# A kernel of four layers: two normalisations moved to ScalarE, a wait moved to its readers, clearings cut up

## Chip, core, metric

One core of a Trainium2 chip runs the whole program in one launch. The metric is device time in microseconds, the median of several executions. The times of single instructions come from one profiled execution.

## The reference

2048 tokens (16 sequences of 128) of 256 numbers pass through four layers, each `x = x + layer(normalised x)`, where the normalisation takes the mean off a token's 256 numbers and divides by the root of variance + 1e-5.

```python
x = x + _L0_xattn_ref(16, 128, 256, time_decay, time_first, _layernorm(x), ctx)   # a decaying recurrence over time
x = x + _L0_ffn_ref(_layernorm(x), Wq, keys, e_down, e_up)                        # product keys: top 8 of 2048 experts
x = x + _L1_xattn_ref(_layernorm(x), ctx, Wq, bq, Wkv, bkv, Wp, bp)               # 16 heads, q, k, v rounded to 8 bits
x = x + _L1_ffn_ref(_layernorm(x), gate_w, shared_gate_w, w13, w2, ...)           # 60 experts, top 4, one shared
```

In the attention layer the queries are `x @ Wq + bq`, and each head's 16 numbers are divided by a scale, the largest magnitude over 127, and rounded. In the last layer a router of 60 logits and one shared gate, `x @ gate_w.T`, picks the four experts of a token.

## The kernel before

The tokens lie in 16 tiles of 128 x 256 (`resid`). Each layer is a stage, and a stage is one or more blocks. In a block every engine has its own queue in the order written; between two blocks is a barrier of all engines. Engines wait for each other on counting semaphores. `link` makes an engine wait for its own last instruction before the next.

The blocks around the change, in order of time:

- The second block of the product keys (`stage_product_keys`, from L632). Beside its own work it projects the keys of the attention: per tile ScalarE copies the turned rows into one of two staging buffers (L762) and issues their store to memory itself (L765). At its end ScalarE waits until all 16 stores have landed (L766 and L767), so the barrier waits too.
- The query block (`stage_attention`, L882 to L993). SyncE loads the query weights and bias, the values, two late weights, the keys of the first pair (four loads, L874), and then stores each tile's turned queries (L895). GpSimd clears `qrows`, where 48 of each head's 64 columns are data and 16 are padding, and `vh` (each 2048 numbers of 16 bits per partition, L905, L907), and then per tile writes the rounded queries three times side by side (L913). VectorE finishes the statistics (`norm_statistics`, L74), normalises two tiles (`norm_tile`, L101), and then per tile normalises tile i + 2 and makes the rounded queries of tile i (L951 to L957). ScalarE takes a root (L94), and per tile copies the transposed tile out of PSUM (L927) and, three tiles behind, the turned rows (L920). TensorE first runs 40 matmuls on nothing (`keep_busy`, L70), then per tile transposes tile i (L110), projects tile i - 1 (L979) and turns the rows of tile i - 3 (L967).
- The attention blocks, not touched.
- The router block (first block of `stage_experts`, L1384). VectorE finishes the statistics and normalises all 16 tiles into `d_xn_all` (L1416), then takes each tile's logits, its largest 8 and their places (L1420 to L1423). ScalarE copies the transposed tiles out (L1407). TensorE transposes a tile (L1440), multiplies the one before it with the gates (L1448) and runs two idle matmuls.

In `work`, row 2 is the reciprocal root of each tile's tokens and `mv[:, i, 0]` the mean:

```python
nc.vector.tensor_scalar(xn[:, i % 4, :], resid[:, i, :], mv[:, i, 0:1], work[:, 2, i:i + 1],
                        ALU.subtract, ALU.mult).then_inc(normed, 1)
```

Of the kernel before, what the change touches and what calls it, by code (L numbers as in the profile page):

```python
# [10 lines left out]
ALU = mybir.AluOpType  # L11
# [80 lines left out]
def norm_std(nc, act, work, var_ready, std_ready, layer):  # L92
    act.wait_ge(var_ready, layer + 1)
    nc.scalar.activation(work[:, 1, :], work[:, 0, :], ACT.Sqrt).then_inc(std_ready, 1)  # L94

# [222 lines left out]
def stage_product_keys(nc, ctx, sem, sb, ps, g):  # L318
# [48 lines left out]
    def first(name, shape, dtype=F32):  # L367
# [30 lines left out]
        "rstd_ready paired v_scaled v_ready v_tr v_back "  # L398
# [6 lines left out]
    with nc.Block() as block:  # L405
# [10 lines left out]
        def _(pool):  # L416
# [33 lines left out]
            pool.wait_ge(s["rstd_ready"], 1)  # L450
# [31 lines left out]
        def _(dve):  # L482
            link = counter(dve, g["dve_chain"], g["dve_steps"])
            norm_statistics(nc, dve, link, stats, mv, work, s["var"], s["std"], layer, s["rstd_ready"])
# [118 lines left out]
    act1 = sb("pk_act1", [P, PK_ROWS, BLK])  # L603
    keys_d = nc.dram_tensor("keys", (P, HEADS // 2, TOKENS), BF16, kind="Internal").ap()
# [27 lines left out]
    with nc.Block() as block:  # L632
# [120 lines left out]
        def _(act):  # L753
# [12 lines left out]
            for u in range(2):  # L766
                act.wait_ge(s[f"k_out{u}"], TILES // 2 * 16)  # L767
# [51 lines left out]
def stage_attention(nc, ctx, sem, sb, ps, g):  # L819
# [62 lines left out]
    with nc.Block() as block:  # L882
        @block.sync
        def _(sp):
# [4 lines left out]
            sp.dma_start(wp[:, :, :], g["wp_d"].rearrange("(c p) n -> p c n", p=P)).then_inc(s["late_in"], 16)  # L889
            for r in range(2):  # L890
                for u in range(2):
                    load_keys(sp, 0, u, r)
# [10 lines left out]
        def _(pool):  # L903
            nc.gpsimd.tensor_copy(identb[:, :], ident[:, :])
            nc.gpsimd.memset(qrows[:, :, :, :], 0.0).then_inc(s["consts"], 1)  # L905
            link = counter(pool, g["pool_chain"], g["pool_steps"])
            link(nc.gpsimd.memset(vh[:, :, :, :, :, :], 0.0))  # L907
            pool.wait_ge(s["consts"], 1)
            for i in range(TILES):
                pool.wait_ge(s["quantised"], i + 1)  # L910
                if i >= 2:
                    pool.wait_ge(s["rows_tr"], i - 1)
                nc.gpsimd.tensor_copy(qrows[:, i % 2, :, 0:K3].rearrange("p h (j d) -> p h j d", j=3),  # L913
                                      q_int[:, i % 2, :, :].unsqueeze(2).to_broadcast([P, HEADS, 3, HD])).then_inc(s["q_rows"], 1)

# [7 lines left out]
        def _(act):  # L923
            norm_std(nc, act, work, s["var"], s["std"], layer)
            for i in range(TILES):
                act.wait_ge(s["transposed"], tiles_done + i + 1)
# [9 lines left out]
        def _(dve):  # L936
            link = counter(dve, g["dve_chain"], g["dve_steps"])
            norm_statistics(nc, dve, link, stats, mv, work, s["var"], s["std"], layer)
            for i in range(2):
                norm_tile(nc, dve, i, resid, xn, mv, work, s["normed"], s["transposed"], tiles_done)  # L940
            for i in range(TILES):
                if i + 2 < TILES:
                    norm_tile(nc, dve, i + 2, resid, xn, mv, work, s["normed"], s["transposed"], tiles_done)
# [16 lines left out]
        def _(pe):  # L960
            keep_busy(nc, ident, psQ[:, 1, :], 40)
# [359 lines left out]
def stage_experts(nc, ctx, sem, sb, ps, g):  # L1321
# [62 lines left out]
    with nc.Block() as block:  # L1384
# [18 lines left out]
        def _(act):  # L1403
            norm_std(nc, act, work, s["var"], s["std"], layer)
            for i in range(TILES):
# [598 lines left out]
```

## Time and profile before

| | us |
|---|---|
| median of 3 executions | 1732.2 (1730.02 to 1732.36) |
| the profiled execution | 1731.35 |
| its span | 1729.6 |
| TensorE busy | 1443.6 (83%) |
| VectorE busy | 1313.3 (76%) |
| ScalarE busy | 859.4 (50%) |
| GpSimd busy | 425.0 (25%) |

The span is what the hardware profiler saw from the first to the last instruction of the same execution; the times of rows count from its start. In the rows PE is TensorE's matmuls, PEld its weight loads, DVE is VectorE, ACT ScalarE, POOL GpSimd, SP SyncE, and a q behind a name its queue of transfers. L12 is line 12. A share of the whole span says little about the two short stages of the change, the query block from 510 to 555 us and the router block from 1238 to 1262 us, so their rows are read one by one below.

### The profile page before, as it was taken

Reading aid. Unit: us, or ns where it says so; the run is one execution under the profiler, and the core shown is the slowest. Engines: PE = TensorE matmul, PEld = TensorE weight load, DVE = VectorE, ACT = ScalarE, POOL = GpSimd, SP = SyncE. Lnnn points to the kernel's source line nnn. Section 1 sums busy time; section 2 is a strip of 40 time slices with the busy share of each in tenths; the row PEclk is TensorE's granted clock in tenths of the full one; section 3 lists DMA queues with packets and bytes.
Section 4 is the critical chain, followed back from the end, with each engine's and each line's share of the span. In section 5 each row is a group of like instructions: output and inputs, shape, how many; then the busy total and the mean of one; then the engine's idle time right before and its main releaser. Section 6 shows DMA issues by size and latency. Waiting matters only on the chain. (4 is left out here: it accounts for less than half of the span.)

```text
span 1729.6 us, 34504 instructions
## 1 busy us (share of the span) xinstructions
PE 1443.6 (83%) x11624; PEld 979.4 (57%) x11624; DVE 1313.3 (76%) x2954; ACT 859.4 (50%) x1382; POOL 425.0 (25%) x663
## 2 busy tenths in 40 slices
PE   3578988999877888888877888888899999999990
PEld 1233456777764455555544545555755578888870
DVE  7879869787868999999989999999782134443346
ACT  5401311111115999989888989899121123333330
POOL 0046013232324311111111111111007623334440
PEclk9689999999998899999999999999999999999995
DMA  4140199000025999999999999999223356477767
GB/s 122 49 146 1 44 299 130 16 13 20 13 62 126 170 176 180 179 184 180 190 151 186 173 184 171 186 167 167 80 74 151 106 185 200 159 258 229 267 217 252
DMA packets 546911, 253.53 MB, mean 147 GB/s; under 512 B 466225, under 2 KB 529842, under 8 KB 545362
## 3 DMA queue, kind: packets, MB, share of 16 engines
q1 hardware_dynamic: 518850, 220.75, 61.2%
q0 software_dynamic: 8976, 24.65, 3.7%
q10 hardware_dynamic: 18944, 6.29, 1.7%
q8 instruction: 83, 1.36, 0.3%
q14 instruction: 58, 0.48, 0.1%
HBM read 131.47 MB, written 59.10 MB: 110 GB/s over the span
## 5 line engine op out<-in xcount | busy, mean ns | idle before, releaser
L1250 DVE TENSOR_SCALAR_CACHE_REDUCE c_scores<-c_psS,c_sq 128x1024 f32<-128x1024 f32 x256 | 313.4, 1277 | 20.7 <-PE c_psS L1056 20.4
L1250 DVE TENSOR_SCALAR_CACHE_REDUCE ctxT<-c_psS,c_sq 128x1024 f32<-128x1024 f32 x256 | 313.3, 1276 | 3.1 <-ACT c_counts L1218 1.4
L1056 PE MATMUL c_psS<-c_kh,c_qh 48*128 48x512 bf16 x1024 | 201.8, 396 | 108.3 <-DVE c_scores L1250 58.5
L1218 ACT ACTIVATE c_counts<-c_scores,c_row 128x2048 int16<-128x2048 f32 x128 | 255.5, 1996 | 18.4 <-DMA c_countsD<-c_counts 15.4
L1218 ACT ACTIVATE c_counts<-ctxT,c_row 128x2048 int16<-128x2048 f32 x128 | 255.3, 1995 | 12.8 <-DMA c_countsD<-c_counts 8.3
L1083 PE MATMUL c_psO<-c_countsD,c_vh 128*32 128x128 f16 x3072 | 216.4, 221 | 1.4 <-issue 1.4
L1149 POOL TENSOR_SCALAR c_row<-c_row 128x1 f32<-128x1 f32 x256 | 73.9, 289 | 554.9 <-DVE c_scores L1250 289.6
L1083 PEld LDWEIGHTS c_psO<-c_countsD,c_vh 128*32 128x32 f16 x3072 | 185.2, 97 | 1.6 <-issue 1.6
L1761 PE MATMUL d_psH<-d_colsT,d_wide 128*128 128x128 f32 x1476 | 185.6, 276 | 0.1
L1761 PEld LDWEIGHTS d_psH<-d_colsT,d_wide 128*128 128x128 f32 x1476 | 173.9, 189 | 0.6 <-issue 0.5
L1056 PEld LDWEIGHTS c_psS<-c_kh,c_qh 48*128 48x128 bf16 x1024 | 48.5, 93 | 211.4 <-DVE c_scores L1250 99.7
L1834 DVE TENSOR_TENSOR d_b_hidden<-d_b_gate,d_psH 128x128 f32<-128x128 f32 x123 | 35.4, 287 | 173.8 <-ACT d_b_gate L1813 173.8
L1728 POOL DMA_INDIRECT sorted_y<-d_rows_out,d_xn_all x123 | 118.1, 960 | 191.6 <-DVE d_rows_out L1844 171.1
L809 PE MATMUL b_psO<-pk_up,buffer 128*128 128x256 f32 x512 | 117.1, 388 | 8.3 <-DVE resid L740 8.3
L809 PEld LDWEIGHTS b_psO<-pk_up,buffer 128*128 128x128 f32 x512 | 99.0, 195 | 30.0 <-DVE buffer L735 12.8
L353 PE MATMUL b_psD<-xnT,pk_downT 128*128 128x512 f32 x256 | 113.5, 597 | 2.4 <-PEq L405 1.6
L1066 PE MATMUL c_psP<-ident,c_counts 128*128 128x128 f32 x512 | 113.6, 304 | 0.0
L1083 PE MATMUL c_psO<-c_countsT,c_vh 128*32 128x128 f16 x1024 | 104.0, 223 | 11.2 <-DMA c_countsD<-c_counts 11.2
L1226 ACT ACTIVATE c_countsT<-c_psP 128x256 int32<-128x256 int32 x256 | 97.0, 379 | 27.9 <-PE c_psP L1066 22.9
L362 ACT ACTIVATE pk_act<-b_psD 128x512 f32<-128x512 f32 x64 | 38.2, 597 | 130.7 <-PE b_psD L353 130.7
L1812 ACT ACTIVATE d_b_gate<-d_psH 128x128 f32<-128x128 f32 x123 | 34.1, 278 | 120.0 <-PE d_psH L1761 120.0
L663 POOL CAST pk_rows<-pk_rows 128x256 bf16<-128x256 f32 x48 | 43.3, 902 | 194.4 <-DVE pk_rows L723 192.4
(261 smaller groups left out, 2264.8 us busy)
## 6 DMA issues: line engine op xcount, KB each, us to landing
d_wide<-in_wide_d SPq DMA_DIRECT2D x123, 624.0 KB
d_xn_all<-sorted_x SPq DMA_DIRECT2D x123, 130.0 KB
sorted_x<-zeros SPq DMA_DIRECT2D x1, 15744.0 KB, 59.6
ctxT<-sorted_y SPq DMA_DIRECT2D x16, 512.0 KB
c_qh<-c_qT SPq DMA_DIRECT2D x14, 384.0 KB, 5.1
keys<-pk_packed ACTq DMA_DIRECT2D x16, 256.0 KB, 3.0
c_qT<-c_staged SPq DMA_DIRECT2D x16, 256.0 KB, 2.9
c_countsD<-c_counts SPq DMA_TRANSPOSE x256, 4.1
```

What stands on the lines that cost most here:

```text
L353: last = nc.tensor.matmul(psD[:, n % 2, :], downT[:, c, r * P:(r + 1) * P], xnT[:, c, blk * BLK:(blk + 1) * BLK], start=(c == 0), stop=(c ...
L663: copy = nc.gpsimd.tensor_copy(piece, k_hat[:, part, :, :])
L809: last = nc.tensor.matmul(psO[:, 0:DIM], hid[:, r, :], up[:, r, :], start=(r == 0), stop=(r == PK_ROWS - 1))
L1056: nc.tensor.matmul(psS[:, half, r * BLK:(r + 1) * BLK], qh[rows, q, u, i * P:(i + 1) * P], kh[rows, q, u, half * BLK:(half + 1) * BLK], st ...
L1066: last = nc.tensor.transpose(psP[:, j % 2, c, :], pairs[:, c * P:(c + 1) * P], ident[:, :])
L1083: last = nc.tensor.matmul(psO[rows, bank, t0:t0 + P], vh[:, q, c // 2, c % 2, u, :], turned.bitcast(F16), start=(c == 0), stop=(c == TILES ...
L1149: nc.gpsimd.tensor_scalar(r[:, 2:3], r[:, 0:1], r[:, 1:2], LN255, ALU.min, ALU.add).then_inc(s["bias_ready"], 1)
L1218: nc.scalar.activation(counts[:, j % RING, :], score_row(j), ACT.Exp, bias=row[:, j % RING, 2:3], scale=-1.0, accum_out=sums[:, q, place:p ...
L1226: nc.scalar.activation(countsT[:, j % RING, :, :, :].rearrange("p c k z -> p (c k z)").bitcast(I32), psP[:, j % 2, 0:PAIRED, :].rearrange( ...
L1250: nc.vector.tensor_scalar(score_row(j)[:, half * HALFW:(half + 1) * HALFW], psS[:, half, :], sq[:, q, i, u:u + 1], None, ALU.mult, ALU.min ...
L1728: nc.gpsimd.indirect_dma_start(out=expert_rows, out_offset=bass.IndirectOffsetOnAxis(ap=row_slot(slot)[:, TAG:TAG + 1].bitcast(U32), axis= ...
L1761: last = nc.tensor.matmul(psH[0:width, x % 2, k * P:(k + 1) * P], w_up(x, c, k * P, width), colsT[:, x % 2, c, :], start=(c == 0), stop=(c ...
```

## The change

It does five things.

1. Queries and router: VectorE makes one more small table, `work[:, 3] = -mean * reciprocal root` (`norm_shift`), and ScalarE normalises each tile as `resid * scale + shift` (`norm_tile_scalar`). In the query block it is two tiles ahead of the tile that it copies out, in the router block three.
2. The wait for the 16 stores of keys leaves the end of ScalarE's queue in the product-key block. SyncE waits for them ahead of the four loads of keys, GpSimd ahead of its first tile.
3. `qrows` is cleared in its padding columns only.
4. `vh` is cleared in four pieces, behind GpSimd's tiles 2, 4, 6 and 8.
5. 24 warm-up matmuls instead of 40 in the query block.

The semaphore `rstd_ready` becomes one of the whole program, so its values go 1, 2, 3 through the three stages that use it.

```diff
+def norm_shift(nc, mv, work, ready):
+
+    nc.vector.scalar_tensor_tensor(work[:, 3, :], mv[:, :, 0], -1.0, work[:, 2, :], ALU.mult, ALU.mult).then_inc(ready, 1)
+
+
+def norm_tile_scalar(nc, xn, resid, work, i, normed):
+    nc.scalar.activation(xn, resid[:, i, :], ACT.Identity, bias=work[:, 3, i:i + 1], scale=work[:, 2, i:i + 1]).then_inc(normed, 1)
...
+    g["k_out"] = [s["k_out0"], s["k_out1"]]
...
-            for u in range(2):
-                act.wait_ge(s[f"k_out{u}"], TILES // 2 * 16)
...
             sp.dma_start(wp[:, :, :], g["wp_d"].rearrange("(c p) n -> p c n", p=P)).then_inc(s["late_in"], 16)
+            for u in range(2):
+                sp.wait_ge(g["k_out"][u], TILES // 2 * 16)
             for r in range(2):
...
-            nc.gpsimd.memset(qrows[:, :, :, :], 0.0).then_inc(s["consts"], 1)
+            nc.gpsimd.memset(qrows[:, :, :, K3:PADDED], 0.0).then_inc(s["consts"], 1)
             link = counter(pool, g["pool_chain"], g["pool_steps"])
-            link(nc.gpsimd.memset(vh[:, :, :, :, :, :], 0.0))
             pool.wait_ge(s["consts"], 1)
+            for u in range(2):
+                pool.wait_ge(g["k_out"][u], TILES // 2 * 16)
             for i in range(TILES):
...
+                if i in (2, 4, 6, 8):
+                    q, c = divmod(i // 2 - 1, 2)
+                    link(nc.gpsimd.memset(vh[:, q, c * 4:(c + 1) * 4, :, :, :], 0.0))
...
+            def norm(i):
+                if i >= 4:
+                    act.wait_ge(s["transposed"], tiles_done + i - 3)
+                norm_tile_scalar(nc, xn[:, i % 4, :], resid, work, i, s["normed"])
+
+            act.wait_ge(g["rstd_ready"], 2)
+            for i in range(2):
+                norm(i)
             for i in range(TILES):
+                if i + 2 < TILES:
+                    norm(i + 2)
                 act.wait_ge(s["transposed"], tiles_done + i + 1)
...
-            for i in range(2):
-                norm_tile(nc, dve, i, resid, xn, mv, work, s["normed"], s["transposed"], tiles_done)
+            norm_shift(nc, mv, work, g["rstd_ready"])
             for i in range(TILES):
-                if i + 2 < TILES:
-                    norm_tile(nc, dve, i + 2, resid, xn, mv, work, s["normed"], s["transposed"], tiles_done)
...
-            keep_busy(nc, ident, psQ[:, 1, :], 40)
+            keep_busy(nc, ident, psQ[:, 1, :], 24)
...
+            act.wait_ge(g["rstd_ready"], 3)
+            for i in range(3):
+                norm_tile_scalar(nc, xn_all[:, i, 0:DIM], resid, work, i, s["normed"])
             for i in range(TILES):
+                if i + 3 < TILES:
+                    norm_tile_scalar(nc, xn_all[:, i + 3, 0:DIM], resid, work, i + 3, s["normed"])
                 act.wait_ge(s["transposed"], tiles_done + i + 1)
...
-            for i in range(TILES):
-                nc.vector.tensor_scalar(xn_all[:, i, 0:DIM], resid[:, i, :], mv[:, i, 0:1], work[:, 2, i:i + 1],
-                                        ALU.subtract, ALU.mult).then_inc(s["normed"], 1)
+            norm_shift(nc, mv, work, g["rstd_ready"])
```

ScalarE's queue in the query block, from the root's end on, first as it stood (the line numbers are those of each kernel's own text; `xnT` is the transposed tile, `c_staged` the turned rows):

```order
L927 ACTIVATE xnT<-c_psT 128x2x128 [waits transposed] x4
L920 ACTIVATE c_staged<-c_psR 128x1024 [waits c_rows_tr]
L927 ACTIVATE xnT<-c_psT 128x2x128 [waits transposed]
L920 ACTIVATE c_staged<-c_psR 128x1024 [waits c_rows_tr]
L927 ACTIVATE xnT<-c_psT 128x2x128 [waits transposed]
```

and now:

```order
L103 ACTIVATE xn<-resid,work 128x256 [waits rstd_ready]
L103 ACTIVATE xn<-resid,work 128x256 x2
L952 ACTIVATE xnT<-c_psT 128x2x128 [waits transposed]
L103 ACTIVATE xn<-resid,work 128x256
L952 ACTIVATE xnT<-c_psT 128x2x128 [waits transposed]
L103 ACTIVATE xn<-resid,work 128x256 [waits transposed]
L952 ACTIVATE xnT<-c_psT 128x2x128 [waits transposed]
L103 ACTIVATE xn<-resid,work 128x256 [waits transposed]
L952 ACTIVATE xnT<-c_psT 128x2x128 [waits transposed]
L934 ACTIVATE c_staged<-c_psR 128x1024 [waits c_rows_tr]
```

A normalised tile stands ahead of each copy, and three ahead of the first. GpSimd's queue in the same block before:

```order
L904 CAST c_identb<-ident 128x128
L905 MEMSET c_qrows 128x2048
L907 MEMSET c_vh 128x2048
L913 CAST c_qrows<-c_q_int 128x16x48 [waits c_quantised,c_consts,pool_chain]
L913 CAST c_qrows<-c_q_int 128x16x48 [waits c_quantised]
L913 CAST c_qrows<-c_q_int 128x16x48 [waits c_rows_tr,c_quantised] x14
```

and now, to the second piece of the clearing:

```order
L914 CAST c_identb<-ident 128x128
L915 MEMSET c_qrows 128x32x16
L924 CAST c_qrows<-c_q_int 128x16x48 [waits b_k_out1,c_quantised,b_k_out0,c_consts]
L924 CAST c_qrows<-c_q_int 128x16x48 [waits c_quantised]
L924 CAST c_qrows<-c_q_int 128x16x48 [waits c_rows_tr,c_quantised]
L928 MEMSET c_vh 128x512
L924 CAST c_qrows<-c_q_int 128x16x48 [waits c_rows_tr,c_quantised,pool_chain]
L924 CAST c_qrows<-c_q_int 128x16x48 [waits c_rows_tr,c_quantised]
L928 MEMSET c_vh 128x512
```

The two clearings of 2048 left the front, and the first tile waits for the stores of keys as well. VectorE's queue, from the end of the statistics into the first tile, before:

```order
L85 TENSOR_TENSOR work<-work 128x16 [waits dve_chain]
L101 TENSOR_SCALAR xn<-resid,mv,work 128x256 [waits dve_chain]
L101 TENSOR_SCALAR xn<-resid,mv,work 128x256 x2
L951 TENSOR_TENSOR c_q_row<-c_psQ,c_bq 128x256 [waits c_w_in,c_projected]
L952 TENSOR_REDUCE c_amax<-c_q_row 128x16 [waits dve_chain]
L953 TENSOR_SCALAR c_q_scale<-c_amax 128x16 [waits dve_chain]
L954 RECIPROCAL c_amax<-c_q_scale 128x16 [waits dve_chain]
L957 TENSOR_TENSOR c_q_int<-c_q_row,c_amax 128x256 [waits dve_chain]
L101 TENSOR_SCALAR xn<-resid,mv,work 128x256
L951 TENSOR_TENSOR c_q_row<-c_psQ,c_bq 128x256 [waits c_projected]
L952 TENSOR_REDUCE c_amax<-c_q_row 128x16 [waits dve_chain]
```

and now:

```order
L85 TENSOR_TENSOR work<-work 128x16 [waits dve_chain]
L99 SCALAR_TENSOR_TENSOR work<-mv,work 128x16 [waits dve_chain]
L973 TENSOR_TENSOR c_q_row<-c_psQ,c_bq 128x256 [waits c_w_in,c_projected]
L974 TENSOR_REDUCE c_amax<-c_q_row 128x16 [waits dve_chain]
L975 TENSOR_SCALAR c_q_scale<-c_amax 128x16 [waits dve_chain]
L976 RECIPROCAL c_amax<-c_q_scale 128x16 [waits dve_chain]
L979 TENSOR_TENSOR c_q_int<-c_q_row,c_amax 128x256 [waits dve_chain]
L973 TENSOR_TENSOR c_q_row<-c_psQ,c_bq 128x256 [waits c_projected]
L974 TENSOR_REDUCE c_amax<-c_q_row 128x16 [waits dve_chain]
```

The normalisation is gone from between two tiles, and one small operation stands in its place at the front.

## Rows read from the trace of the kernel before

**Rows 1.** Timeline into the query stage: start, us, what, count [idle before <-releaser].

```profile
507.07 0.52 ACTq L765 DMA_DIRECT2D keys<-pk_packed  x1
...
510.43 6.19 PE L70 MATMUL c_psQ<-ident 128*128 128x256 bf16 x40 [4.45 <-PEq L632]
...
511.63 2.58 DVE L78 TENSOR_SCALAR work<-mv 128x16 f32<-128x16 f32 x1
512.38 1.81 POOL L907 MEMSET c_vh<- 128x2048 f16 x1
...
513.94 2.47 SPq L874 DMA_DIRECT2D c_kh<-keys  x4
...
515.62 1.06 DVE L101 TENSOR_SCALAR xn<-resid,mv,work 128x256 f32<-128x256 f32 x3
...
518.55 0.43 DVE L951 TENSOR_TENSOR c_q_row<-c_psQ,c_bq 128x256 f32<-128x256 f32 x1 [1.87 <-PE c_psQ L979]
```

**Rows 2.** Transfers from 500 to 560 us: KB each, median us from issue to landing.

```profile
keys<-pk_packed ACTq DMA_DIRECT2D x1, 256.0 KB, 2.8
...
c_bq<-in_bq_d SPq DMA_DIRECT2D x1, 128.0 KB, 3.6
```

**Rows 3.** Timeline, one tile of the query loop.

```profile
522.69 0.42 DVE L951 TENSOR_TENSOR c_q_row<-c_psQ,c_bq 128x256 f32<-128x256 f32 x1
...
523.10 1.03 PE L979 MATMUL c_psQ<-c_wq,xnT 128*128 128x256 f32 x4
...
524.62 1.02 ACT L920 ACTIVATE c_staged<-c_psR 128x1024 bf16<-128x1024 bf16 x1 [0.76 <-PE c_psR L967]
524.76 0.42 DVE L951 TENSOR_TENSOR c_q_row<-c_psQ,c_bq 128x256 f32<-128x256 f32 x1
524.89 0.20 PEld L110 LDWEIGHTS c_psT<-ident,xn 128*128 128x128 f32 x2 [0.49 <-DVE xn L101]
...
525.54 0.38 ACT L927 ACTIVATE xnT<-c_psT 128x256 f32<-128x256 f32 x1
```

**Rows 4.** Timeline, the last two tiles of the query loop.

```profile
547.17 0.41 DVE L951 TENSOR_TENSOR c_q_row<-c_psQ,c_bq 128x256 f32<-128x256 f32 x1
...
548.91 0.42 DVE L951 TENSOR_TENSOR c_q_row<-c_psQ,c_bq 128x256 f32<-128x256 f32 x1
...
549.05 0.83 POOL L913 CAST c_qrows<-c_q_int 128x768 bf16<-128x768 int16 x1 [0.91 <-DVE c_q_int L957]
...
549.81 0.17 DVE L953 TENSOR_SCALAR c_q_scale<-c_amax 128x16 f32<-128x16 f32 x1
```

**Rows 5.** ScalarE, 512 elements out of PSUM, without and with a bias per partition.

```profile
L362 ACT ACTIVATE pk_act<-b_psD x64: 597/597/600, 182.2 to 437.8; 128x512 f32<-128x512 f32 x64
...
L215 ACT ACTIVATE a_vT<-a_psV,a_bv x8: 680/687/689, 61.8 to 77.6; 128x512 f32<-128x512 f32 x8
```

**Rows 6.** Timeline, the router.

```profile
1241.57 5.25 DVE L1416 TENSOR_SCALAR d_xn_all<-resid,mv,work 128x256 f32<-128x256 f32 x16
...
1246.74 0.21 DVE L1420 COPY d_logits<-d_psL 128x61 f32<-128x61 f32 x1
...
1247.10 0.63 PE L1448 MATMUL d_psL<-d_gates,xnT 128*128 128x61 f32 x4 [2.07 <-DVE d_logits L1420]
...
1252.71 0.22 DVE L1420 COPY d_logits<-d_psL 128x61 f32<-128x61 f32 x1
...
1260.07 0.22 DVE L1420 COPY d_logits<-d_psL 128x61 f32<-128x61 f32 x1
```

**Rows 7.** Windows: busy us of each engine, granted clock (PEclk), DMA share, GB/s.

```profile
531.00:551.00 20.00, 16.19 (x132) 12.70 (x132) 18.36 (x58) 12.66 (x19) 9.21 (x11) 1.00 0.62 145
...
511.00:514.00 3.00, 3.00 (x17) 2.07 (x15) 2.97 (x11) 0.68 (x1) 3.00 (x2) 0.50 0.57 158
1248.00:1251.00 3.00, 3.00 (x19) 2.87 (x18) 2.07 (x14) 0.77 (x2) 0.00 (x0) 0.54 0.00 0
554.00:570.00 16.00, 8.92 (x30) 1.89 (x30) 14.37 (x23) 10.85 (x12) 7.72 (x16) 0.50 0.55 116
```

More of the change, by code:

```diff
@@ L397, in stage_product_keys @@
         "hot_ready out_done added "
-        "rstd_ready paired v_scaled v_ready v_tr v_back "
+        "paired v_scaled v_ready v_tr v_back "
         "k_in k_consts k_projected k_scaled k_split k_ready k_tr k_stored k_out0 k_out1").split()}
@@ L448, in round_values @@
                 nc.gpsimd.tensor_scalar(v_int[:, c, part], v_raw[:, c, part], ROUND, None, ALU.subtract).then_inc(s["v_ready"], 1)
-            pool.wait_ge(s["rstd_ready"], 1)
+            pool.wait_ge(g["rstd_ready"], 1)
             for i in range(NORMED_AHEAD):
@@ L483, in _ @@
             link = counter(dve, g["dve_chain"], g["dve_steps"])
-            norm_statistics(nc, dve, link, stats, mv, work, s["var"], s["std"], layer, s["rstd_ready"])
+            norm_statistics(nc, dve, link, stats, mv, work, s["var"], s["std"], layer, g["rstd_ready"])
             def largest_keys(i):
@@ L1924, in build @@
         g["dve_steps"], g["pool_steps"] = [0], [0]
-        for name in ("dve_chain", "pool_chain", "v_in", "v_saved", "ctx_in", "ident_ready", "zeros_ready", "zeroed") + NORM_SEMAPHORES:
+        for name in ("rstd_ready", "dve_chain", "pool_chain", "v_in", "v_saved", "ctx_in", "ident_ready", "zeros_ready", "zeroed") + NORM_SEMAPHORES:
             g[name] = sem(name)
```

## Prediction

> **What bounds the kernel now.** I read the timeline first, in the two places that the diff touches, because both are stages that start behind a barrier of all engines: whatever they save moves everything behind them forward, unless a load is waited for there. The chain of waits names the next stage's start only. Then came the groups by line for prices, and the windows for TensorE's clock.
>
> The boundary into the query stage: ScalarE issues the last store of the keys, its landing is waited for, and only then all engines start again [rows 1]. That store takes 2.8 us to land [rows 2]: issued at 507.07, landed at 509.87, all start at about 510.4, 0.5 us behind the landing. VectorE's first small operation behind the 16 aggregations takes 2.58 us, and the same shape takes 0.17 elsewhere [rows 1, 4]; GpSimd is clearing a buffer all that time, and the operation ends (514.21) where the second clearing ends (514.19).
>
> The query loop: VectorE starts a tile every 2.07 us, TensorE's weight loads stand idle 0.49 us of that, waiting for VectorE's normalised tile, and ScalarE waits for the transposed rows [rows 3]. So VectorE bounds it. For the last two tiles there is nothing left to normalise, and VectorE starts the next one after 1.74 us [rows 4].
>
> The router: VectorE normalises all 16 tiles in one row of 5.25 us before it takes the first logits, TensorE has run full and waits 2.07 us for it, and its clock falls to the 1.2 GHz level for about 3 us [rows 6, 7]. In the steady part a tile takes (1260.07 - 1252.71) / 9 = 0.82 us [rows 6].
>
> **The change part by part.** All times below come from the one profiled execution (1731.35 us, span 1729.60); the median of the three runs is 1732.20, 0.85 above, and I apply the sum to the median.
>
> *The boundary.* ScalarE no longer waits at the end. Its issue ends at 507.07 + 0.52 = 507.59; with the same 0.5 us that now lies between landing and start, the stage begins at 508.1 instead of 510.43 [rows 1]: **-2.3 us**. The wait goes to two queues. SyncE has it in front of the four loads of keys, behind five loads; what it holds up is these four and the 16 stores of query rows behind them, and the five take 3.5 us (510.4 to 513.94) [rows 1], so it is reached at 511.6. GpSimd has it in front of its first tile, due at 508.1 + 6.0 + 1.9 = 516.0 (below). Both come after the landing at 509.87, so I cost them at nothing; GpSimd's tile would wait only if the store took 9 us to land. The other bound is that the barrier is late for another reason and the 2.3 stay. The query weights and bias are fetched from the same start as before; the bias lands 3.6 us after its issue at 0.4 [rows 2], so 4.0 in, ahead of the first projection below.
>
> *The head of the query stage.* Before, the first normalisation starts at 515.62, 5.19 us in, and the first tile is taken up at 518.55, 8.12 us in [rows 1]. Now GpSimd clears only the padding, 512 elements. One of 2048 takes 1.81 [rows 1]: a quarter is 0.45 in proportion, and even twice that is over before the aggregation ends at 1.2. So the 2.58 falls to 0.17: 2.41 less, and the normalisation could start at 2.78. Added: the shift on VectorE (128x16, 0.21 with its gap, by the spacing of the small operations), so ScalarE begins at 3.0. One tile on ScalarE has no row. ScalarE's 128x256 copy out of PSUM takes 0.38 [rows 3]; a bias per partition adds 0.687 - 0.597 = 0.09 [rows 5], and here bias and scale are both per partition: 0.38 + 0.18 = 0.56. Bounds: 0.38 if such operands are free, 0.7 if each costs twice that and SBUF as a source some more. I take 0.56, since both additions have a row. Consecutive operations of ScalarE overlap by 0.10 (1.02 long, the next 0.92 later) [rows 3], so a step is 0.47. The order puts three tiles ahead of the first evacuation, which starts at 3.0 + 3 x 0.47 = 4.4 and ends at 4.8; projection 1.03 and hand-overs, first tile taken up at 6.0. **-2.1 us.** The 24 warm-up matmuls end before that: 24/40 of 6.19 is 3.7 [rows 1], and the first transposes are due at 3.6.
>
> The Trainium skill (ScalarE: Activation LUTs, What ACT_TABLE_LOAD costs) gives 186 ns plus 0.833 ns an element and 93 ns for each per-partition operand. By it a tile would be 0.585 us; the sum would lose under 0.1 us in each stage.
>
> *The query loop.* VectorE loses the normalisation in 14 of 16 tiles. Its period without it is in the trace, 1.74. Before, from the first tile to the sixteenth: 548.91 - 518.55 = 30.36 [rows 1, 4]; now 15 x 1.74 = 26.1: **-4.3 us**. What is late next? TensorE's loads need 2.07 - 0.49 = 1.58. ScalarE needs 0.92 for the rows, 0.47 for the new tile and 0.28 for the evacuation, 1.67. ScalarE and TensorE together: store starts, 0.92, normalise 0.47, evacuate 0.38, from the next projection to the next store 1.52 (523.10 to 524.62), hand-overs of about 0.1: 3.4 for two tiles, 1.7 [rows 3]. All under 1.74, but by hundredths; this is the least safe term. Nothing else is on it: ScalarE was idle in every tile, and GpSimd's conversion (0.83) is half a period.
>
> *Four clearings of 512 elements* on GpSimd, behind tiles 2, 4, 6 and 8. Each is 0.45 to 0.5 (as above), so GpSimd stays under 1.4 of 1.74. Do they hold VectorE? The 2.58 us shows that a clearing can hold a small tensor_scalar of VectorE. In the period without normalisation that one starts just before GpSimd's conversion ends (549.81 against 549.05 + 0.83 = 549.88) and keeps its 0.17 [rows 4]; the clearing follows the conversion, and what then runs on VectorE is a reciprocal and a two-input product. I take nothing; the bound is 4 x 0.5 = 2.1.
>
> The Trainium skill (SBUF — State Buffer, Who interferes with whom) says that VectorE and GpSimd share one pair of ports that is locked for a whole instruction, that a tensor_scalar can want it, and that a product of two SBUF inputs contends only with GpSimd's reads. The stall of 2.58 agrees. Its rule would also have made the tensor_scalar at 549.81 wait 0.07 for the conversion's end; the row shows no wait, so the sum stays as it is, where the rule would add 16 x 0.07 = 1.1 us.
>
> *The router.* VectorE's first normalisation started at 1241.57 [rows 6]. Now: shift 0.21, ScalarE starts at 1241.83, four tiles ahead of the first evacuation (4 x 0.47) to 1243.7, evacuation 0.38, logits 0.63, first taken up at 1244.85 instead of 1246.74: 1.9. From there 15 tiles at 0.82 are 12.3 against 13.33 now (1260.07 - 1246.74), since VectorE's queue is free and TensorE doesn't wait: 1.0. **-2.9 us.** ScalarE needs 0.47 + 0.28 = 0.75 of the 0.82.
>
> Sum: 2.3 + 2.1 + 4.3 + 2.9 = 11.6 us. 1731.35 - 11.6 = 1719.75 against the profiled execution; against the median **1720.6**. The attention loop, the experts and the tail are not touched and shift.
>
> **The rivals.**
> *A, ScalarE becomes the bound.* If its operations don't overlap when each waits for a semaphore, a query tile needs 1.02 + 0.56 + 0.38 + 0.05 = 2.0, so 13 tiles give back 13 x 0.26 = 3.4; a router tile needs 0.98 against 0.82, 12 x 0.16 = 1.9 back. 1725.9. For it: only hundredths of margin. Against: the overlap of 0.10 is seen across a wait already met.
> *B, TensorE's clock falls once in each stage.* Before, it is at the 1.2 GHz level in the head of the query stage, after 4.45 us of idling [rows 1, 7], and in the router after 2.07. The new idle stretches are shorter (about 2 at the boundary), but 16 warm-up matmuls are gone. A fall in the router costs what it cost: six tiles in 1252.71 - 1246.74 = 5.97 against 4.9, 1.1 us. In the query loop 3.4 us at half speed, with 1.58 a tile turned to 3.16, lose 0.9 tiles, 1.5 us. 1723.2. The Trainium skill (TensorE: Matmul & The Clock Gate, Part 1) has the throttled level as the default that activity must lift, which speaks for it.
> *C, the clearings hold VectorE* for their whole length: 2.1 back, 1722.7.
> *D, the wait moves instead of going*: a landing as late as the readers need it, or the barrier waits for stores of its own accord. The 2.3 don't come, 1722.9.
> *E, slower than before: the array stays at 1.2 GHz.* In the first 16 us of the attention stage it does [rows 7], with TensorE busy about half the time. If the query loop, thinner now and less warmed up, stayed there, its tile would cost 3.16: 15 x 3.16 = 47.4 against 26.1, 21.3 lost, 1741.9. It decides from the point where 8 of the 15 tiles run at that level (8.2 x 1.42 = 11.6). Against it: the loop before runs at a granted clock of 1.00 from 531 to 551 [rows 7], with more idling than it will have.
>
> **How the numbers follow.** Forecast 0.52, A 0.15, B 0.14, C 0.07, D 0.04, E 0.03, and 0.05 for something outside the two stages. The forecast's own range is 1718 to 1723 (0.7 or 0.38 for the tile on ScalarE, half of C). To take in most of A I go up to 1726, and down to 1717.5 for a loop in which the last store's landing or the attention stage's clock falls better: 8 in 10. A measurement here can tell about 0.2%, 3.5 us. All cases but E and part of the rest are below 1728.7: faster 0.92, within 0.05, slower 0.03.
>
> **What would show it.** In the changed profile: the stage starts at about 508.1 on all engines; the first small tensor_scalar takes 0.17; a tile on ScalarE 0.56 to 0.6; the query loop turns every 1.74 us, also in tiles 2 to 8; the first logits are taken up 3.0 us after ScalarE's first tile starts, and the router turns every 0.82 without a fall of the clock. A period of 1.9 to 2.0 with ScalarE never idle is A; windows at 0.50 in the loop are B or E; a reciprocal or product of 0.5 us beside a clearing is C; a start at 510.4 is D. I would be wrong if the attention stage started less than 6 us earlier than now.

## Result, and the profile after

| | before | changed |
|---|---|---|
| median, us | 1731.11 (4 runs, 1730.01 to 1732.36) | 1717.63 (4 runs, 1714.78 to 1720.3) |
| ratio | | 0.991, 95% interval 0.9892 to 0.9928 |
| profiled execution, its span | 1731.35, 1729.6 | 1720.3, 1718.5 |

The change is faster by 0.7 to 1.1%: 13.5 us by the medians, 15.6 by the ratio. The forecast was 11.6 us. The profiled execution happens to be the slowest of the changed kernel's four. Below, a stage lasts from its first instruction to the first of the next; all numbers are us.

| part | before | changed | forecast | found |
|---|---|---|---|---|
| three blocks ahead of the last store's issue | 507.07 | 506.04 | 0 | -1.0 |
| from that issue to the query stage | 3.31 | 1.18 | -2.3 | -2.1 |
| query stage, to the first row of queries | 8.17 | 7.67 | -2.1 | -0.5 |
| 15 tiles of its loop | 30.36 | 28.26 | -4.3 | -2.1 |
| its end | 5.90 | 5.65 | 0 | -0.25 |
| attention stage | 683.94 | 681.57 | 0 | -2.4 |
| router block | 23.78 | 20.89 | -2.9 | -2.9 |
| rest | | | 0 | +0.2 |

So by the trace the touched places give 7.9 us, not 11.6, and the times say 13.5 to 15.6. The two errors have opposite signs, and the larger one lies outside the two stages. First the head, in the timeline of the changed kernel (against [rows 1]) and its list of transfers (against [rows 2]):

```profile
506.04 0.52 ACTq L775 DMA_DIRECT2D keys<-pk_packed  x1
...
507.27 2.78 PE L70 MATMUL c_psQ<-ident 128*128 128x256 bf16 x24 [2.32 <-PEq L642]
...
507.64 0.48 SPq L894 DMA_DIRECT2D c_bq<-in_bq_d  x1
...
508.47 0.17 DVE L78 TENSOR_SCALAR work<-mv 128x16 f32<-128x16 f32 x1
...
510.25 1.58 ACT L103 ACTIVATE xn<-resid,work 128x256 f32<-128x256 f32 x3 [1.36 <-DVE work L99]
...
511.74 0.36 ACT L952 ACTIVATE xnT<-c_psT 128x256 f32<-128x256 f32 x1
...
513.17 1.67 PE L1001 MATMUL c_psQ<-c_wq,xnT 128*128 128x256 f32 x4 [1.34 <-DMA c_bq<-in_bq_d]
...
514.88 0.43 DVE L973 TENSOR_TENSOR c_q_row<-c_psQ,c_bq 128x256 f32<-128x256 f32 x1 [4.67 <-PE c_psQ L1001]
...
517.01 0.43 DVE L973 TENSOR_TENSOR c_q_row<-c_psQ,c_bq 128x256 f32<-128x256 f32 x1 [0.30 <-PE c_psQ L1001]
```

```profile
c_bq<-in_bq_d SPq DMA_DIRECT2D x1, 128.0 KB, 5.5
```

The barrier no longer waits for the store, L78 takes 0.17, and ScalarE starts 3.0 us in, as forecast. But TensorE stands idle for 1.34 us before the first projection. The copy that the projection also needs (L952) ends at 512.10, and the last 1.07 us are a wait for the bias, which took 5.5 us to land, not 3.6. TensorE then runs at the 1.2 GHz level (second window below): the first projection takes 1.67 where the one in the run e5 below takes 1.10, and the second row comes 2.13 us after the first. Next, four lines of the loop (against [rows 3, 4]):

```profile
519.68 0.17 DVE L975 TENSOR_SCALAR c_q_scale<-c_amax 128x16 f32<-128x16 f32 x1
...
521.42 0.56 DVE L975 TENSOR_SCALAR c_q_scale<-c_amax 128x16 f32<-128x16 f32 x1
521.43 0.52 POOL L928 MEMSET c_vh<- 128x512 f16 x1
...
543.14 0.42 DVE L973 TENSOR_TENSOR c_q_row<-c_psQ,c_bq 128x256 f32<-128x256 f32 x1
```

Beside each of the four clearings VectorE's small tensor_scalar takes 0.56 instead of 0.17, and one row follows the other after 2.13 us instead of 1.75. Last the router (against [rows 6]), and windows, in the columns of [rows 7]:

```profile
1233.38 2.08 ACT L103 ACTIVATE d_xn_all<-resid,work 128x256 f32<-128x256 f32 x4 [1.36 <-DVE work L99]
...
1236.47 0.22 DVE L1445 COPY d_logits<-d_psL 128x61 f32<-128x61 f32 x1 [3.12 <-PE d_psL L1473]
```

```profile
1237.00:1245.00 8.00, 8.00 (x80) 7.88 (x80) 7.17 (x39) 8.00 (x20) 0.00 (x0) 1.00 0.12 51
...
514.00:516.00 2.00, 2.00 (x7) 1.54 (x7) 1.02 (x3) 0.69 (x2) 0.00 (x0) 0.50 1.02 296
```

The first logits come 3.09 us after ScalarE's first tile starts, and the clock stays up in this execution.

### The profile page after: what moved, and what is told of

The parts are those of the page before. It is cut to its first block and busy times, and to the rows that moved or that the text cites. A ratio compares the mean times of both kernels' runs of the same rounds, so it can differ in the third digit from the quotient of the medians.

```text
span 1718.5 us, 34477 instructions
## 1 busy us (share of the span) xinstructions
PE 1443.5 (84%) x11608; PEld 978.2 (57%) x11608; DVE 1302.9 (76%) x2924; ACT 872.4 (51%) x1414; POOL 421.2 (25%) x666
## 5 line engine op out<-in xcount | busy, mean ns | idle before, releaser
L673 POOL CAST pk_rows<-pk_rows 128x256 bf16<-128x256 f32 x48 | 43.3, 902 | 194.8 <-DVE pk_rows L733 192.8
```

Source lines behind the costliest of these rows:

```text
L673: copy = nc.gpsimd.tensor_copy(piece, k_hat[:, part, :, :])
```

## Experiments

The ratio is to the kernel before, run on the same chip in the same session, with its 95% interval. Medians of kernels from different sessions compare less well: the kernel before itself had 1732.1 to 1734.4 in them. Stages are those of the one profiled execution.

| kernel | median | ratio | query | attention | router |
|---|---|---|---|---|---|
| e1 changed, again | 1716.62 | 0.9895 (0.9875 to 0.9915) | 41.00 | 680.14 | 20.89 |
| e2 wait back | 1720.22 | 0.9913 (0.9893 to 0.9934) | 39.96 | 681.86 | 22.54 |
| e3 query on VectorE | 1721.52 | 0.9926 (0.9906 to 0.9947) | 44.60 | 680.40 | 20.89 |
| e4 router on VectorE | 1718.64 | 0.9908 (0.9888 to 0.9928) | 41.56 | 679.79 | 23.80 |
| e5 late values | 1715.19 | 0.9894 (0.9879 to 0.9909) | 39.99 | 680.28 | 22.54 |
| e6 clearings aside | 1717.29 | 0.9906 (0.9888 to 0.9924) | 39.97 | 681.14 | 20.90 |
| e7 both | 1716.46 | 0.9904 (0.9889 to 0.9919) | 38.37 | 676.03 | 20.90 |
| e8 before, again | 1733.50 | 0.9997 (0.9982 to 1.0011) | 44.20 | 687.66 | 23.79 |
| e9 before, ScalarE +15 | 1733.17 | 0.9995 (0.9979 to 1.0011) | 45.24 | 684.67 | 22.15 |
| e10 before, VectorE +49 | 1738.12 | 1.0026 (1.0014 to 1.0037) | 46.91 | 684.98 | 23.80 |
| e11 before, 24 matmuls | 1725.10 | 0.9954 (0.9935 to 0.9972) | 43.87 | 678.62 | 23.78 |
| e12 e9 + e10 + e11 | 1729.75 | 0.9980 (0.9966 to 0.9994) | 48.30 | 679.27 | 23.78 |
| e13 changed, TensorE +16 | 1720.21 | 0.9926 (0.9903 to 0.9948) | 41.54 | 682.45 | 22.54 |
| e14 e11, TensorE +16 | 1729.93 | 0.9987 (0.9972 to 1.0002) | 43.93 | 680.27 | 25.05 |
| e15 changed, 40 matmuls | 1722.33 | 0.9942 (0.9921 to 0.9964) | 40.57 | 683.80 | 20.89 |
| e16 e7, 8 matmuls | 1714.59 | 0.9902 (0.9879 to 0.9925) | 39.76 | 675.86 | 22.53 |
| e17 e11, TensorE +32 | 1732.36 | 0.9998 (0.9987 to 1.0010) | 43.93 | 687.81 | 23.79 |
| e18 changed, TensorE +32 | 1722.58 | 0.9946 (0.9924 to 0.9967) | 40.97 | 686.11 | 22.54 |

### The change's parts, undone one by one (e1 to e4)

e1 has no edit.

> The changed kernel once more, unedited. By the trace (theory T) the change is worth 2.1 us at the boundary, 2.9 in the query stage and 2.9 in the router, 7.9 in all, and the rest of what was measured is variation between executions: the ratio to before is 0.9945 to 0.996. By theory H (something outside the two stages is systematically shorter too, as the product keys by 1.0 us and the attention stage by 2.4 were in the two profiles) it is 0.991 to 0.993 again, and the attention stage of the profile is again 681 to 682 us instead of 684.

The gain is 18 us here, on theory H's side and even beyond its range. e2:

```diff
                 act.dma_start(keys_d[:, :, i * P:(i + 1) * P], k_staged[:, i % 2, :, :]).then_inc(s[f"k_out{i % 2}"], 16)
+            for u in range(2):
+                act.wait_ge(s[f"k_out{u}"], TILES // 2 * 16)
```

> The changed kernel with the wait for the stores back at ScalarE's end. Theory T: the query stage starts 3.2 to 3.4 us behind the issue of the last store instead of 1.2, and the time is 2.1 us above e1. The bias of the queries lands 3.6 us after its issue again if the late landing (5.5) came from sharing the transfer engines with the last store, which would give about 1.5 us of it back, so 0.6 to 1.0 us above e1; 5.5 again if it came from the values behind it.

The stage starts 3.31 us behind the last store's issue again, but the bias lands after 4.5 us, neither the 3.6 nor the 5.5 that I had named, instead of 5.2 (e1), the first row comes 6.42 us in instead of 7.10, and the loop takes 27.88, since the second row is not late. Issue to end of the stage is 3.31 + 39.96 = 43.3 against 1.18 + 41.0 = 42.2 (e1) and 42.8 (changed): moving the wait is worth 0.5 to 1.1 us, not 2.1. The rest of the distance to e1 in the profile is a fall of the clock in the router and a longer attention stage. The median is 3.6 above e1, not 0.6 to 2.1. e3 puts `norm_tile` back in VectorE's query loop and takes ScalarE's calls out:

> The changed kernel with the queries' normalisation back on VectorE; clearings, wait and 24 warm-up matmuls stay changed. Theory T: the loop of 15 tiles takes 30.4 us again, up to 31.4 if a clearing still holds VectorE 0.4 us each time, against 28.3; the first tile is taken up as late as in the changed kernel since the bias is awaited: 2.1 to 3.1 us above e1. If ScalarE's normalisation were what brings time outside the stage, more than 4.

The query stage takes 44.6, 3.6 above e1, and the median is 4.9 above. By what I had written, more than 4 spoke for time outside the stage; the attention stage is 680.40 against 680.14, so this trace shows none there. The loop takes 31.10: the tensor_scalar takes 0.36 beside each clearing, 0.19 more, here with the clearing ahead of it:

```profile
521.07 0.52 POOL L928 MEMSET c_vh<- 128x512 f16 x1
521.26 0.36 DVE L968 TENSOR_SCALAR c_q_scale<-c_amax 128x16 f32<-128x16 f32 x1
```

e4 puts `tensor_scalar` back into VectorE's router queue for all 16 tiles:

> The changed kernel with the router's normalisation back on VectorE. Theory T: the router block takes 23.8 us instead of 20.9, with a fall of the clock about 1248 us minus the gain so far, and the time is 2.9 us above e1. Rival: part of it is given back in the sorting behind it, so that it is under 1.5.

23.80 against 20.89: 2.9 in the trace, 2.0 by the medians. So all parts do what they are for, and none of the three carries the surplus: the attention stage stays under 682 in all of them.

### What the query stage lost (e5 to e7)

e5 moves the values' load, and with it those of `bp` and `wp`, behind the keys':

```diff
-            sp.dma_start(values[:, :, :, :].rearrange("p c z d -> p (c z d)"), g["turned_d"]).then_inc(g["v_in"], 16)
...
             for r in range(2):
                 for u in range(2):
                     load_keys(sp, 0, u, r)
+            sp.dma_start(values[:, :, :, :].rearrange("p c z d -> p (c z d)"), g["turned_d"]).then_inc(g["v_in"], 16)
```

> The changed kernel with the loads of the values and of the two late weights issued behind the four loads of keys instead of ahead of them. If the bias of the queries lands late because it shares the transfer engines with the values (and the last store), it lands 3.6 us after its issue or less, TensorE's first projection starts 5.25 us into the query stage as in e2 instead of 5.7 to 6.0, the first row of queries is taken up at 6.3 to 6.5 us in instead of 7.1 to 7.7, and the query stage is 1.0 to 1.6 us shorter. Rival: it is the last store alone that it collides with; then it lands after 5 us again and nothing changes. The attention stage must not start later for want of the values: if it does, this costs what the load is late.

```profile
511.61 1.10 PE L1001 MATMUL c_psQ<-c_wq,xnT 128*128 128x256 f32 x4 [0.41 <-DMA c_bq<-in_bq_d]
...
512.74 0.43 DVE L973 TENSOR_TENSOR c_q_row<-c_psQ,c_bq 128x256 f32<-128x256 f32 x1 [3.17 <-PE c_psQ L1001]
...
514.50 0.42 DVE L973 TENSOR_TENSOR c_q_row<-c_psQ,c_bq 128x256 f32<-128x256 f32 x1
```

The bias lands after 4.5 us, the first projection stands 5.0 us in and takes 1.10 instead of 1.67, and the next row comes 1.76 later. The stage is 1.0 shorter than e1's. Over the 20 profiles the bias takes 5.0 to 5.5 us where both the last store and the values run beside it (8 profiles), 3.6 to 4.8 beside the values alone (9) and 3.7 to 4.7 beside the store alone (3). So both together make it late. How far one alone does is open, since the kernel before, unedited, has 3.6 in its first profile and 4.6 in its second (e8). e6:

```diff
                 if i in (2, 4, 6, 8):
+                    pool.wait_ge(g["dve_chain"], scale_steps + 4 * (i + 1))
```

(`scale_steps` is VectorE's own count when tile 0's tensor_scalar is done.)

> The changed kernel with each of the four clearings held back until VectorE's small tensor_scalar of the next tile is done, so that it runs beside the reciprocal and the product. Theory of the lock: the four tensor_scalars that take 0.56 take 0.17 again, nothing else grows, the loop of 15 tiles takes 26.7 us instead of 28.25 (1.56 less), and the time is 1.6 us below e1. Rival: a clearing holds any VectorE operation beside it, so a reciprocal or a product of 0.5 to 0.9 shows up and the loop stays at 28.2.

```profile
522.12 0.17 DVE L977 TENSOR_SCALAR c_q_scale<-c_amax 128x16 f32<-128x16 f32 x1
522.33 0.25 DVE L978 RECIPROCAL c_amax<-c_q_scale 128x16 f32<-128x16 f32 x1
522.36 0.52 POOL L930 MEMSET c_vh<- 128x512 f16 x1 [0.17 <-DVE c_q_scale L977]
522.62 0.42 DVE L981 TENSOR_TENSOR c_q_int<-c_q_row,c_amax 128x256 int16<-128x256 f32 x1
```

The product lies inside the clearing and keeps its 0.42; the reciprocal, which starts 0.03 ahead of it, keeps its 0.25; no tensor_scalar is over 0.2, and the loop takes 26.73 as expected (the prediction had 26.1). e7 has both edits:

> Both edits together. If they are independent, the query stage takes 38.2 to 38.8 us instead of 41.0 to 41.6, and the time is 2.6 to 3.2 us below the changed kernel's, about 1714. Rival: with both, TensorE or ScalarE ends up as what a tile waits for and the loop does not go below 27.2.

The query stage takes 38.37, 2.6 less than e1's, with a loop of 26.35. The median does not show it: it is 1716.46, and the ratios of e5, e6 and e7 lie inside e1's interval. A gain of 2.6 us is less than these runs can tell.

### Where the surplus is (e8 to e12)

> The kernel before once more, unedited, for a second profile. The two stages must come out as in the first (44.4 and 23.8 us). Theory T: the attention stage, 683.9 us in the first profile, comes out anywhere between 680 and 684, as it is variation. Theory H: it is 683 to 684 again, against 679.8 to 681.9 in five profiles with the changed front, and the time is 1731 to 1735.

The attention stage takes 687.66, so the surplus is there, and the wide range of the kernel before (1725 to 1739 over all runs) is too. Numbered from 0 by VectorE's 512 operations on scores, and each timed to the start of the next, one step stands out. Number 359 takes 4.7 to 4.8 us in both profiles of the kernel before and 1.4 to 1.8 in the changed kernel's eight (to e7), with code that is the same. The place of an engine's code is the number of instructions that stand ahead of it in that engine's queue. The traces show loads of code all through the run (queues q8 and q14 of the transfers), and theory L says that the surplus hangs on how the places fall in these loads. The next three kernels each mean to give one engine the place that it has in the change: e9 with 30 waits on ScalarE, e10 with 98 on VectorE, e11 with the 16 matmuls taken out.

```diff
+            for _ in range(30):
+                act.wait_ge(g["v_in"], 16)
...
-            keep_busy(nc, ident, psQ[:, 1, :], 40)
+            keep_busy(nc, ident, psQ[:, 1, :], 24)
```

> The kernel before with 30 more waits at the head of ScalarE's queue in the query block, each already met: as many instructions as the change adds to ScalarE. Nothing else differs. Theory L (loads of code): the two stalls of VectorE in the attention stage that both profiles of the kernel before show at the same place (scoring step 359 by 3.3 us and step 295 by 2.1 to 2.6 us, one with the loads of code of two queues at the same moment) hang on where ScalarE's instructions fall in its loads; then at least one of them goes, and the attention stage takes 680 to 682 us instead of 683.9 and 687.7. Rival V: they come from another engine's place or from the moment at which the stage starts; both stay.

> The kernel before with 98 more waits, already met, on VectorE between the first normalised tiles and the first row of queries, in time in which it waits for TensorE. Loads of code of 8 KB hold 128 instructions of 64 bytes by the spacing of ScalarE's loads in the trace, so 98 more are in place like the 30 fewer that the change leaves. Theory L, for VectorE: the stalls at steps 359 and 295 go, attention 680 to 682 us; the query stage may be up to 3 us longer. If it is ScalarE's place, they stay.

> The kernel before with 24 instead of 40 warm-up matmuls in the query block, so 32 instructions fewer on TensorE. If TensorE's place decides, the stalls go and the attention stage takes 680 to 682 us. If not, they stay. In the query stage itself nothing changes, since VectorE's first normalised tile is awaited: 44.0 to 44.8 us.

> The three edits together in the kernel before. By theory L in any form the attention stage takes 680 to 682 us, and this kernel's time is 3 to 5 us below that of before but for what the 98 waits cost in the query stage. By theory S (it is the moment of the start, or SyncE's or GpSimd's place) it stays at 684 to 688.

In the records two waits share an instruction, so e9 adds 15 and e10 adds 49, not the 30 and 98 that were meant. Counted in the records ahead of the attention stage, the change adds 14 on ScalarE and 4 on GpSimd and takes 15 from VectorE and 32 from TensorE. So e9 has the change's place on ScalarE but for one instruction; e10 shows only that another place of VectorE changes little. For VectorE's own, e3 can be read: it has the count of the kernel before on VectorE, and two fewer on ScalarE, and keeps the short attention stage, 680.40. e9 equals the kernel before, with 684.7 in the attention stage; its step 359 falls to 1.7, but step 369 rises by 1.6. e10 is 4.5 us slower by its ratio (2.4 to 6.4), of which the query stage shows 2.5 to 2.7. e11 is 8 us faster, with 0.3 to 0.6 of it in the query stage: 16 matmuls that were hardly on any path. e12 has the short attention stage as well, and loses 4 us in the query stage to the waits.

### The matmuls or their place (e13 to e18)

In e13 and e14 (in e17 and e18 with 64 for 32):

```diff
             keep_busy(nc, ident, psQ[:, 1, :], 24)
+            for _ in range(32):
+                pe.wait_ge(g["v_in"], 16)
```

> The changed kernel with 32 waits, already met, on TensorE behind the 24 warm-up matmuls: as many instructions as 16 matmuls have with their weight loads. Theory L (place in the loads of code): the attention stage takes 684 to 688 us again, with the stalls of the kernel before (steps 295, 359), and the time is 4 to 8 us above the changed kernel's, 1721 to 1725. Theory M (the matmuls themselves): attention stays at 680 to 682, the time at 1716 to 1718.

> The kernel before with 24 warm-up matmuls, as e11, and 32 waits, already met, behind them. Theory L: back at the kernel before's time, 1732 to 1734, with the attention stage at 684 to 688. Theory M: as e11, 1725 and 679.

> The changed kernel with 40 warm-up matmuls again. Both theories: attention 684 to 688, the time 5 to 9 us above the changed kernel's. In the query stage the matmuls end 4.6 us in instead of 2.8 and so delay the first transposes by about 1.0 us; the clock may stay up in the head, so the first row of queries at 7.0 to 7.7 us in, as now, since the bias is awaited.

> The changed kernel with the values' load behind the keys' and the clearings held aside (e7), and 8 warm-up matmuls instead of 24, so TensorE's later code sits 32 instructions earlier still. The query stage as in e7 (38.4 us) or up to 1.5 us longer if the clock falls in its head. Theory L: the attention stage moves, in a direction that it doesn't tell (676 to 688). Theory M: fewer matmuls, no harm, 680 to 682 again, or shorter.

The 32 waits are 16 instructions, so e13 and e14 restore half the place. They lose 3.6 and 4.8 us of median against e1 and e11, with no matmul added, but the attention stage takes 682.45 and 680.27, under the 684 to 688 that theory L had for both: in these two profiles half the place doesn't bring the long stage back, and in e14 2.0 us of the longer span lie ahead of the query stage and 1.3 in the router. e15 loses 5.7. e16 has the shortest attention stage, 675.9, and the lowest median, 1714.6, but its ratio is not to be told from e1's. The whole place:

> The kernel before with 24 warm-up matmuls and 64 waits already met behind them, which make 32 instructions, as many as the 16 matmuls with their weight loads. Theory L (place): TensorE's later code stands where it stood before: 1732 to 1734, the attention stage 684 to 688 us with the stalls at steps 295 and 359. Theory M (the matmuls themselves, with a small cost of any padding): 1726 to 1730.

> The changed kernel with 64 waits already met behind the 24 warm-up matmuls, 32 instructions. Theory L: as e15, which has the same place with 40 matmuls: 1721 to 1724, attention 683 to 686 us. Theory M: 1717 to 1720.

e17 is the kernel before again (ratio 0.9998), without the 16 matmuls, and e18 equals e15, which has them: 1722.58 and 1722.33. The matmuls are worth nothing that these runs can tell (e17's interval is 2 us either way); their 32 instructions' place is worth 7.3 us in the kernel before (e17 less e11) and 6.0 in the changed one (e18 less e1) by the medians. These come from different sessions, and by the ratios it is 7.6 and 8.8. The attention stage says the same. Over the 7 profiles with TensorE's code where the kernel before has it, it takes 683.8 to 687.8, mean 685.6; over the 10 where the change has it, 676.0 to 681.9, mean 679.9.

The steps of the attention stage, averaged over the same 7 and 10 profiles, differ by 5.9 us in sum. Three of them make up 4.9: step 359 by 2.3, step 295 by 1.3 (3.72, 4.31, 3.97, 3.92, 2.18, 3.34, 2.86 against 1.67 to 2.51) and step 257 by 1.25 (2.8 to 4.0 in all 7 against 1.8 to 2.2). The rest goes up and down. What happens at step 359 was looked at closely. First e17: the timeline, and the queues of transfers in the 1.0 us from 1013.4 (queue: packets, MB, share of the engines):

```profile
1010.05 1.52 SPq L1208 DMA_TRANSPOSE c_countsD<-c_counts  x1
...
1012.60 5.11 SPq L1208 DMA_TRANSPOSE c_countsD<-c_counts  x2
...
1014.29 1.28 DVE L1252 TENSOR_SCALAR_CACHE_REDUCE ctxT<-c_psS,c_sq 128x1024 f32<-128x1024 f32 x1
...
1016.76 2.00 ACT L1220 ACTIVATE c_counts<-c_scores,c_row 128x2048 int16<-128x2048 f32 x1 [3.08 <-DMA c_countsD<-c_counts]
...
1019.30 1.28 DVE L1252 TENSOR_SCALAR_CACHE_REDUCE c_scores<-c_psS,c_sq 128x1024 f32<-128x1024 f32 x1 [3.52 <-PE c_psS L1058]
```

```profile
q1 hardware_dynamic: 1046, 0.27, 120.6%
q8 instruction: 1, 0.02, 7.1%
q14 instruction: 1, 0.01, 2.6%
```

And e11, the timeline, and the queues from 1006.2 to 1007.2:

```profile
1001.41 1.51 SPq L1206 DMA_TRANSPOSE c_countsD<-c_counts  x1
...
1006.62 1.29 DVE L1250 TENSOR_SCALAR_CACHE_REDUCE ctxT<-c_psS,c_sq 128x1024 f32<-128x1024 f32 x1
1006.68 2.00 ACT L1218 ACTIVATE c_counts<-c_scores,c_row 128x2048 int16<-128x2048 f32 x1 [1.64 <-DMA c_countsD<-c_counts]
...
1008.25 1.28 DVE L1250 TENSOR_SCALAR_CACHE_REDUCE c_scores<-c_psS,c_sq 128x1024 f32<-128x1024 f32 x1
```

```profile
q1 hardware_dynamic: 362, 0.09, 191.8%
```

In e17 a load of code (queue q8, 16 KB, 9 to 17 us apart here) starts just as step 359 does. The transposing transfers of the counts are under way then; ScalarE waits 3.08 us for the one issued at 1010.05, and then TensorE and VectorE wait too. In e11 the load comes 2.0 us later and the step takes 1.64. Over the 20 profiles:

| q8's load starts, against step 359 | profiles | step 359 takes |
|---|---|---|
| within 0.3 us | before, e8, e13, e15, e17, e18 | 3.8 to 5.0 |
| 0.5 to 3.4 us later | changed, e1 to e7, e11, e12, e16 | 1.4 to 1.9 |
| 4.7 to 4.8 us earlier | e9, e10, e14 | 1.7 to 2.4 |

The smaller load on q14 starts within 0.3 us as well in three of the six profiles of the table's first row (before, e8, e17) and over 5 us later in the other three. That TensorE's place decides is shown by e11 and e13 to e18. That it acts through this coincidence is not shown, and two things in the traces speak against it as the whole cause:

- The transfer that ScalarE waits for is issued 4.2 to 4.5 us ahead of step 359 in those six profiles and takes 6.3 to 6.6 us to land; in the other 14 it is issued 5.2 to 5.7 us ahead and takes 4.8 to 5.9. So about 1 us of the 2.4 by which it lands later was there before the load of code began.
- At step 295 the same reading fails. With the load 0.2 to 0.6 us ahead (before, e8, e17) the step takes 3.3 to 4.3, but e9 and e10 take 3.9 to 4.0 with no load within 7 us, and e14 takes 1.55 with one 0.8 ahead. At step 257 a load starts 0.1 to 1.5 us ahead in all 20 profiles. The two with 0.1 and 0.2 (e15, e18) take 4.0, but e10 takes 3.9 with 0.9, and the changed kernel 2.2 with 0.4.

How the place turns into time is open.

## Why the prediction was wrong

- **"The attention loop, the experts and the tail are not touched and shift."** This step failed, and with it the 0 for cutting the warm-up. I costed the 16 matmuls by what waits for them, which was right (e17, e18: nothing that the runs can tell), and not by the 32 instructions that no longer stand ahead of everything TensorE runs later. That is worth 6 to 9 us: 7.3 and 6.0 by the medians, 7.6 and 8.8 by the ratios. Every rival had the same gap; the 0.05 for "outside the two stages" was all that it had.
- **The boundary**, -2.3: 2.1 came. Rival D did not happen, but the start 2.1 us earlier puts the bias's load beside the last store, so the net is 0.5 to 1.1 (e2).
- **The head**, -2.1: 0.5 came, 1.1 in e1. L78 fell to 0.17, ScalarE starts 3.04 us in, and its tile takes 0.59 against 0.56 taken, so the Trainium skill's 0.585 (ScalarE: Activation LUTs, What ACT_TABLE_LOAD costs) was nearer. The first row comes 1.7 us later than the 6.0 forecast. What failed first is "the bias lands 3.6 us after its issue": a duration read once, with the store already landed (e8 reads 4.6 in the same kernel), and applied where the store still ran. It took 5.5, which costs 1.07. Another 0.5 is the first projection, at the lower clock. The clock fell as in rival B, for one tile, and costs a further 0.4 in the loop.
- **The loop**, -4.3: 2.1 came. The period of 1.74 was right in nine of the ten steps that have neither a clearing nor the low clock (1.74 or 1.75; the tenth takes 1.89), and ScalarE is not the bound (rival A did not happen; nor did E, since the granted clock is 1.00 from 520 to 540). The 2.2 that are missing are 1.56 for the clearings, 0.4 for the second row and 0.15 for that tenth step.
- **The clearings**, 0: they cost 4 x 0.39 = 1.56, and e6 gives it back. Rival C was right in kind, at three quarters of its price. I had placed the clearing behind the tensor_scalar; in the run both start together. The rule of the Trainium skill (SBUF — State Buffer, Who interferes with whom) fits in what is held: the tensor_scalar (0.56), but not the product of two SBUF inputs (0.42 in e6), and in e3 the tensor_scalar for the clearing's remainder (0.36). Which of the two is held when both start together it does not tell from these rows: the records have the tensor_scalar starting 0.01 ahead of the clearing, and still it is the one that ends late. Its further consequence, a hold by the conversion's last 0.07 us, did not show: 0.17 in the tiles without a clearing.
- **The router**, -2.9: 2.9, confirmed by e4. Rival B held in part: in 5 of the 11 profiles with ScalarE's router the clock falls there and 1.65 comes back.
- That the sum came near the measured gain is luck. Two errors nearly cancelled: 3.7 too much inside the stages (11.6 against 7.9), 6 to 9 too little outside. At the old place of TensorE's code (e18, ratio 0.9946) the change is worth 9.4 us, with an interval of 5.7 to 13.2 that holds both 7.9 and 11.6.

That the attention stage starts at least 6 us earlier, which I had made the test, came out at 6.0 with 1.0 of it from upstream; the test said nothing of the surplus, since it looked only as far as the stages that I had summed.

## What to carry over

Count instructions that an edit adds or removes on each engine, even idle ones: in this program with its long unrolled stages 32 of them on TensorE were worth about as much as all of the change's own stages, though the way from the place to the time is not known. Judge a small gain against the kernel with its code padded back to the same place. And where a wait is removed, re-price the transfers that now start beside others: a landing time belongs to its surroundings, and one profile gives it only to within 1 us.

## What the runs showed that was not expected

- 32 instructions fewer ahead of the attention stage on TensorE: 7.3 and 6.0 us (e17 less e11, e18 less e1), 16 of them 3.6 to 4.8 by the medians. At one step, number 359, a load of code that starts within 0.3 us of it goes with 3.8 to 5.0 us instead of 1.4 to 2.4; at steps 257 and 295 this does not sort the long from the short.
- Two waits in a row share one instruction (30 gave 15 records, 98 gave 49, 32 and 64 on TensorE gave 16 and 32).
- A 128 KB load landed after 5.0 to 5.5 us where a 256 KB store and a 1024 KB load ran beside it, and after 3.6 to 4.8 us where only one of the two did.
- A clearing of 512 elements (0.52) holds a small tensor_scalar that starts with it for 0.39 us, and holds no product that runs inside it (0.42).
